# Macaron stages of an eight-core transformer block: new tables of slots for the parts of a tile

**Profiler page.** One profiled execution on the slowest core, in us unless ns is written; L12 is line 12 of the kernel. 1 busy time (PEld: TensorE's weight loads), 2 busy tenths in 40 slices (PEclk: granted clock), 3 DMA queues, 4 the chain that ended last, 5 costly groups with the idle time before them and its releaser, 6 DMA issues. The chain is left out here.

```text
span 973.5 us, 28555 instructions; the slowest of 8 cores (964.6 to 973.5 us)
## 1 busy us (share of the span) xinstructions
PE 835.1 (86%) x9821; PEld 672.1 (69%) x9821; DVE 841.2 (86%) x2974; ACT 790.0 (81%) x2463; POOL 682.0 (70%) x823
## 2 busy tenths in 40 slices
PE   2799999999999999998667946899989998999885
PEld 1477877878777877877545634677767777777665
DVE  6899999999999999997258857899999999999961
ACT  3489999999999999999437834798889889988971
POOL 4788888888888888785410008788888888885650
PEclk9999999999999999999868987899999999999995
DMA  7421322332323332312000017212523233231110
GB/s 202 112 79 51 93 76 73 94 70 77 86 61 94 85 84 73 84 44 51 1 17 1 2 33 190 55 51 68 138 56 102 64 105 89 56 90 53 34 31 6
DMA packets 52682, 68.84 MB, mean 71 GB/s; under 512 B 16829, under 2 KB 37178, under 8 KB 52538
## 3 DMA queue, kind: packets, MB, share of 16 engines
q1 hardware_dynamic: 52538, 67.01, 26.6%
HBM read 35.34 MB, written 0.20 MB: 37 GB/s over the span
## 5 line engine op out<-in xcount | busy, mean ns | idle before, releaser
L639 ACT ACTIVATE f_pr<-f_pr,f_mn 128x96 f32<-128x96 f32 x672 | 244.5, 369 | 17.2 <-DVE f_mn L746 15.3
L548 POOL TENSOR_TENSOR f_qk<-f_qk,f_swap 128x512 f32<-128x512 f32 x168 | 214.3, 1281 | 23.3 <-DVE f_swap L712 23.3
L746 DVE CUSTOM_DVE_ANT_0 f_pr<-f_psS,mask,f_norms 128x96 f32<-128x96 f32 x672 | 176.2, 311 | 3.4 <-PE f_psS L837 2.4
L558 POOL TENSOR_TENSOR f_pr<-f_pr,f_rden 128x384 f32<-128x384 f32 x168 | 136.0, 827 | 36.9 <-DVE f_rden L752 36.7
L817 PE MATMUL f_psQ<-w_high,f_xs_high 128*128 128x512 f32 x252 | 124.1, 492 | 29.8 <-DVE f_swap L712 15.0
L639 ACT ACTIVATION_READ_ACCUMULATOR f_pr<-f_pr,f_mn 128x1 f32 x672 | 130.0, 193 | 0.0
L708 DVE TENSOR_TENSOR f_qk<-f_psQ,f_tabs 128x512 f32<-128x512 f32 x168 | 115.1, 685 | 9.1 <-ACT f_sq L618 8.9
L554 POOL TENSOR_TENSOR f_qk<-f_qk,f_norms 128x512 f32<-128x512 f32 x84 | 87.6, 1043 | 46.8 <-DVE f_norms L738 45.0
L712 DVE TENSOR_TENSOR f_swap<-f_psQ,f_tabs 128x512 f32<-128x512 f32 x168 | 114.6, 682 | 3.3 <-POOL f_qk L548 0.6
L618 ACT ACTIVATE f_sq<-f_psQ 128x512 f32<-128x512 f32 x168 | 96.9, 587 | 18.8 <-PE f_psQ L817 16.3
L845 PE MATMUL f_psTP<-eye,f_pr 128*96 128x128 f32 x672 | 104.9, 279 | 6.3 <-ACT f_prT L646 4.3
(11 more groups left out here) (131 smaller groups left out, 1861.6 us busy)
## 6 DMA issues: line engine op xcount, KB each, us to landing
f_v_half<-f_v SPq DMA_DIRECT2D x42, 384.0 KB, 5.0
f_v_half<-f_v SPq DMA_DIRECT2D x42, 256.0 KB, 3.7
f_wstage<-in_L_ffn_Wqkv SPq DMA_DIRECT2D x24, 384.0 KB, 5.3
f_wstage<-in_L_ffn_Wqkv SPq DMA_DIRECT2D x15, 512.0 KB, 6.4
f_wo<-in_L_ffn_Wo SPq DMA_DIRECT2D x12, 512.0 KB, 5.9
f_w<-in_L_ffn_W SPq DMA_DIRECT2D x12, 341.0 KB
f_v_half<-f_v SPq DMA_DIRECT2D x30, 128.0 KB, 2.7
f_qk<-in_L_ffn_Wqkv SPq DMA_DIRECT2D x6, 256.0 KB, 8.5
```

The costliest lines, as they stand in the source:

```text
L548: nc.gpsimd.tensor_tensor(chunk, chunk, swap[:, k % 2, :], ALU.add).then_inc(rot_ready, 1)
L558: nc.gpsimd.tensor_tensor(group, group, rden[:, 4 * k:4 * k + 4].unsqueeze(2).broadcast_to([P, 4, KEYS]), ALU.mult).then_inc(p_ready, 1)
L639: last = nc.scalar.activation(pr[:, hd, :], pr[:, hd, :], ACT.Exp, scale=-1.0, bias=mn[:, hd:hd + 1], accum_out=row_sum[:, hd:hd + 1])
L746: last = nc.vector.tensor_tensor_reduce(pr[:, hd, :], S[e][:, k % SU * KEYS:(k % SU + 1) * KEYS], const["mask"][:, int(t == 0), :], norms[ ...
```

**Old kernel.**

| what | TensorE | VectorE | ScalarE | GpSimd |
|---|---|---|---|---|
| busy over the span, us | 835.1 (86%) | 841.2 (86%) | 790.0 (81%) | 682.0 (70%) |
| busy in the first macaron stage, 30 to 446 us | 388.09 | 400.04 | 384.53 | 352.32 |
| busy between the stages, 446 to 600 us | 110.06 | 95.61 | 87.57 | 36.81 |
| busy in the second, 625 to 950 us | 292.62 | 300.80 | 287.76 | 256.94 |

**Computes.**

```python
def attn_layer(x, Wqkv, qs, ksc, Wo):
    q, k, v = jnp.split(x @ Wqkv, 3, -1)          # 16 heads of 64
    q = l2norm(q) * qs
    k = l2norm(k) * ksc
    q = q * cos * scale + rotate_half(q) * sin * scale
    k = k * cos * inv + rotate_half(k) * sin * inv
    return local_attention(q, k, v) @ Wo          # window 32, looks one window back

def ffn_layer(x, g, bln, W1, b1, W2, b2):
    xn = (x - mu) / jnp.sqrt(var + 1e-05) * g + bln
    a, gate = jnp.split(xn @ W1 + b1, 2, -1)
    return a * jax.nn.gelu(gate, approximate=False) @ W2 + b2

for i in range(6):
    x = attn_layer(shift_tokens(x), ...) + x
    x = ffn_layer(shift_tokens(x), ...) + x

x = x + 0.5 * stack(layernorm(x))
x = x + alibi_attention(layernorm(x))             # 16 heads of 8, 512 keys
x = x + 0.5 * stack(layernorm(x))
```

**Change tried.** Both tables of PIPELINE are replaced, for four tiles (TPS) and for three (WT). The mean distance between the starts of two tiles goes from 17.05 to 17.38 units in the first, and stays at 18.5 in the second. No operation, operand, buffer or wait is touched. The numbers of one engine may be shifted against those of another, since each list is sorted alone.

```diff
@@ -118,138 +118,138 @@
...
 PIPELINE = {
-    TPS: ([0.0000, 16.8736, 33.9433, 50.9987, 67.9880, 85.0633, 102.0026, 119.1030, 136.1116, 153.1867, 170.2600,
...
-        ("in", 0): {"PE": 0.0000, "ACT": 4.8150, "DVE": 1.4649},
...
-        ("rotate", 0): {"DVE": 4.3726, "POOL": 8.9777},
...
-        ("rotate", 1): {"DVE": 5.3576, "POOL": 13.3446},
...
-        ("norm", 0): {"DVE": 13.7947, "ACT": 20.3252},
...
-        ("qkv", 2): {"PE": 4.8353, "ACT": 10.4572},
...
-        ("kn", 1): {"POOL": 30.0845},
-        ("qkv", 4): {"PE": 9.1350, "DVE": 17.9706},
...
-        ("rot", 2): {"PE": 29.2793, "ACT": 35.5790},
...
-        ("nrm", 1): {"POOL": 42.2705},
...
-        ("nrm", 2): {"POOL": 48.5755},
...
-        ("pt", 0): {"PE": 39.7669, "ACT": 45.7176},
...
-        ("pv", 1): {"PE": 51.5149},
...
-        ("ot", 1): {"DVE": 53.1864},
-        ("wo", 0): {"PE": 54.6232, "DVE": 55.7011},
-        ("shift", 0): {"PE": 56.1283, "POOL": 61.6025, "DVE": 57.3767},
-        ("stats", 0): {"DVE": 58.1279, "POOL": 63.6229},
-        ("xnT", 0): {"PE": 59.9823, "ACT": 67.7991},
...
-        ("out", 0): {"PE": 67.5188, "DVE": 68.1884},
...
+    TPS: ([0.000000, 17.226648, 34.684349, 51.977936, 69.281698, 86.736850, 104.225415, 121.479575, 138.961547,
...
+        ("in", 0): {"PE": 3.333061, "ACT": 8.001119, "DVE": 0.000000},
...
+        ("rotate", 0): {"DVE": 3.744200, "POOL": 10.176463},
...
+        ("rotate", 1): {"DVE": 4.520962, "POOL": 16.280510},
...
+        ("norm", 0): {"DVE": 12.771545, "ACT": 25.672358},
...
+        ("qkv", 2): {"PE": 9.340685, "ACT": 12.568639},
...
+        ("kn", 1): {"POOL": 34.929385},
+        ("qkv", 4): {"PE": 15.443463, "DVE": 16.023225},
...
+        ("rot", 2): {"PE": 34.562658, "ACT": 37.698352},
...
+        ("nrm", 1): {"POOL": 41.879298},
...
+        ("nrm", 2): {"POOL": 51.636059},
...
+        ("pt", 0): {"PE": 42.569193, "ACT": 46.457061},
...
+        ("pv", 1): {"PE": 55.739187},
...
+        ("ot", 1): {"DVE": 52.431455},
+        ("wo", 0): {"PE": 58.649646, "DVE": 56.316657},
+        ("shift", 0): {"PE": 59.799594, "POOL": 59.373749, "DVE": 57.139378},
+        ("stats", 0): {"DVE": 57.782522, "POOL": 65.569068},
+        ("xnT", 0): {"PE": 64.327462, "ACT": 69.476269},
...
+        ("out", 0): {"PE": 71.322700, "DVE": 67.662028},
...
-    WT: ([0.0000, 18.4773, 36.9547, 55.4320, 73.9093, 92.3182, 110.8640, 129.3413, 147.8187, 166.2933, 184.7733,
...
-        ("in", 0): {"PE": 0.5769, "ACT": 0.3933, "DVE": 0.0000},
...
-        ("rotate", 0): {"DVE": 4.1108, "POOL": 7.2359},
...
-        ("rotate", 1): {"DVE": 4.1109, "POOL": 12.4005},
...
-        ("norm", 0): {"DVE": 8.5605, "ACT": 9.8872},
...
-        ("qkv", 2): {"PE": 6.3160, "ACT": 7.5316},
...
-        ("kn", 1): {"POOL": 19.1864},
-        ("qkv", 4): {"PE": 12.2934, "DVE": 17.6162},
...
-        ("rot", 2): {"PE": 20.0219, "ACT": 20.9273},
...
-        ("nrm", 1): {"POOL": 28.0393},
...
-        ("nrm", 2): {"POOL": 33.7486},
...
-        ("pt", 0): {"PE": 25.6502, "ACT": 27.6456},
...
-        ("pv", 1): {"PE": 41.1738},
...
-        ("ot", 1): {"DVE": 41.5722},
-        ("wo", 0): {"PE": 43.6432, "DVE": 44.2476},
-        ("shift", 0): {"PE": 46.6471, "POOL": 46.8248, "DVE": 45.2072},
-        ("stats", 0): {"DVE": 45.6002, "POOL": 48.8645},
-        ("xnT", 0): {"PE": 48.0596, "ACT": 49.3795},
...
-        ("out", 0): {"PE": 55.5250, "DVE": 54.0213},
...
+    WT: ([0.000000, 18.692823, 36.990443, 55.567442, 73.970327, 92.473451, 110.786310, 129.353332, 147.847101,
...
+        ("in", 0): {"PE": 5.190811, "ACT": 0.000000, "DVE": 0.945039},
...
+        ("rotate", 0): {"DVE": 3.592841, "POOL": 5.917608},
...
+        ("rotate", 1): {"DVE": 4.874160, "POOL": 11.840338},
...
+        ("norm", 0): {"DVE": 12.612666, "ACT": 13.816491},
...
+        ("qkv", 2): {"PE": 12.121253, "ACT": 10.427561},
...
+        ("kn", 1): {"POOL": 19.054841},
+        ("qkv", 4): {"PE": 16.337096, "DVE": 17.698247},
...
+        ("rot", 2): {"PE": 25.159667, "ACT": 19.734745},
...
+        ("nrm", 1): {"POOL": 27.583527},
...
+        ("nrm", 2): {"POOL": 33.735048},
...
+        ("pt", 0): {"PE": 32.556002, "ACT": 31.918375},
...
+        ("pv", 1): {"PE": 46.997354},
...
+        ("ot", 1): {"DVE": 40.938867},
+        ("wo", 0): {"PE": 48.749059, "DVE": 45.436504},
+        ("shift", 0): {"PE": 49.500030, "POOL": 44.683705, "DVE": 46.514853},
+        ("stats", 0): {"DVE": 48.221275, "POOL": 47.012257},
+        ("xnT", 0): {"PE": 52.660041, "ACT": 52.091561},
...
+        ("out", 0): {"PE": 58.976939, "DVE": 54.457922},
...
```

More of the change, by code:

```diff
@@ L120 @@
 PIPELINE = {
-    TPS: ([0.0000, 16.8736, 33.9433, 50.9987, 67.9880, 85.0633, 102.0026, 119.1030, 136.1116, 153.1867, 170.2600,
-         187.3745, 204.4540, 221.5540, 238.4787, 255.5816, 272.6513, 289.6555, 306.5920, 323.6608, 340.7878,
-         357.8399, 374.8075, 392.0775], {
-        ("in", 0): {"PE": 0.0000, "ACT": 4.8150, "DVE": 1.4649},
-        ("qkv", 0): {"PE": 0.9274, "ACT": 6.9601},
-        ("rotate", 0): {"DVE": 4.3726, "POOL": 8.9777},
-        ("squares", 0): {"DVE": 4.5541},
-        ("qkv", 1): {"PE": 0.9275, "ACT": 9.0266},
-        ("rotate", 1): {"DVE": 5.3576, "POOL": 13.3446},
-        ("squares", 1): {"DVE": 8.2148},
-        ("norm", 0): {"DVE": 13.7947, "ACT": 20.3252},
-        ("newton", 0): {"DVE": 18.5599},
-        ("kn", 0): {"POOL": 22.5631},
-        ("qkv", 2): {"PE": 4.8353, "ACT": 10.4572},
[L135 to L139, removed]
-        ("kn", 1): {"POOL": 30.0845},
-        ("qkv", 4): {"PE": 9.1350, "DVE": 17.9706},
-        ("qkv", 5): {"PE": 13.5462, "DVE": 15.0387},
-        ("rot", 0): {"PE": 21.4877, "ACT": 27.2705},
-        ("rot", 1): {"PE": 23.5934, "ACT": 29.5000},
-        ("rot", 2): {"PE": 29.2793, "ACT": 35.5790},
[L146 to L157, removed]
-        ("nrm", 1): {"POOL": 42.2705},
[L159 to L162, removed]
-        ("nrm", 2): {"POOL": 48.5755},
[L164 to L168, removed]
-        ("pt", 0): {"PE": 39.7669, "ACT": 45.7176},
-        ("pv", 0): {"PE": 44.3241},
-        ("pt", 1): {"PE": 42.2892, "ACT": 48.9392},
-        ("pv", 1): {"PE": 51.5149},
-        ("ot", 0): {"DVE": 48.2796},
-        ("pt", 2): {"PE": 45.2894, "ACT": 51.7269},
-        ("pt", 3): {"PE": 49.4046, "ACT": 53.8994},
-        ("ot", 1): {"DVE": 53.1864},
-        ("wo", 0): {"PE": 54.6232, "DVE": 55.7011},
-        ("shift", 0): {"PE": 56.1283, "POOL": 61.6025, "DVE": 57.3767},
-        ("stats", 0): {"DVE": 58.1279, "POOL": 63.6229},
-        ("xnT", 0): {"PE": 59.9823, "ACT": 67.7991},
-        ("gate", 0): {"PE": 61.1432, "ACT": 67.9725},
-        ("lin", 0): {"PE": 62.6019, "DVE": 65.6309},
-        ("out", 0): {"PE": 67.5188, "DVE": 68.1884},
-        ("split", 0): {"POOL": 20.3526},
-        ("tables", 0): {"POOL": 20.2112},
-    }),
@@ L187 @@
-    WT: ([0.0000, 18.4773, 36.9547, 55.4320, 73.9093, 92.3182, 110.8640, 129.3413, 147.8187, 166.2933, 184.7733,
-         203.2507, 221.7280, 240.2053, 258.6827, 277.1600, 295.6373, 313.9853], {
-        ("in", 0): {"PE": 0.5769, "ACT": 0.3933, "DVE": 0.0000},
-        ("qkv", 0): {"PE": 2.0429, "ACT": 3.7441},
-        ("rotate", 0): {"DVE": 4.1108, "POOL": 7.2359},
-        ("squares", 0): {"DVE": 6.5933},
-        ("qkv", 1): {"PE": 2.0430, "ACT": 3.7442},
-        ("rotate", 1): {"DVE": 4.1109, "POOL": 12.4005},
-        ("squares", 1): {"DVE": 8.0170},
-        ("norm", 0): {"DVE": 8.5605, "ACT": 9.8872},
-        ("newton", 0): {"DVE": 11.1752},
-        ("kn", 0): {"POOL": 14.9326},
-        ("qkv", 2): {"PE": 6.3160, "ACT": 7.5316},
[L200 to L206, removed]
-        ("kn", 1): {"POOL": 19.1864},
-        ("qkv", 4): {"PE": 12.2934, "DVE": 17.6162},
-        ("qkv", 5): {"PE": 16.4782, "DVE": 16.0918},
-        ("rot", 0): {"PE": 14.7424, "ACT": 14.4895},
-        ("rot", 1): {"PE": 17.3593, "ACT": 17.7368},
-        ("rot", 2): {"PE": 20.0219, "ACT": 20.9273},
[L213 to L224, removed]
-        ("nrm", 1): {"POOL": 28.0393},
[L226 to L229, removed]
-        ("nrm", 2): {"POOL": 33.7486},
[L231 to L235, removed]
-        ("pt", 0): {"PE": 25.6502, "ACT": 27.6456},
-        ("pv", 0): {"PE": 31.7488},
-        ("pt", 1): {"PE": 29.1405, "ACT": 29.1134},
-        ("pv", 1): {"PE": 41.1738},
-        ("ot", 0): {"DVE": 32.6539},
-        ("pt", 2): {"PE": 35.3039, "ACT": 35.6713},
-        ("pt", 3): {"PE": 37.1465, "ACT": 38.4715},
-        ("ot", 1): {"DVE": 41.5722},
-        ("wo", 0): {"PE": 43.6432, "DVE": 44.2476},
-        ("shift", 0): {"PE": 46.6471, "POOL": 46.8248, "DVE": 45.2072},
-        ("stats", 0): {"DVE": 45.6002, "POOL": 48.8645},
-        ("xnT", 0): {"PE": 48.0596, "ACT": 49.3795},
-        ("gate", 0): {"PE": 49.7277, "ACT": 49.6550},
-        ("lin", 0): {"PE": 53.2040, "DVE": 51.9297},
-        ("out", 0): {"PE": 55.5250, "DVE": 54.0213},
-        ("split", 0): {"POOL": 1.1553},
```

(127 more changed lines are left out.)

**Outcome.** New time over old: 0.966, so faster.

The kernel took 941.43 us (median, 938.99 us the lowest) where the kernel before took 972.81 us beside it: ratio 0.966, 95% interval 0.963 to 0.970, so 31 us less. The forecast was 965 us, between 951 and 980 us. In some runs, here one of four at 1020 us, the cores of one die had a lower clock: ratios leave such runs out, and a median that contains one is up to 1.4 us higher for it (without the run at 1020 us it is 940.08 us, 33 us less than before).

What follows compares the result with a forecast made beforehand. The prediction took both macaron stages as bounded by four nearly full in-order engines, VectorE most. From 974.7 us it took 8.5 us for the second stage and 2 us for the first: about 965 us, 8 in 10 between 951 and 980 us.

Steps and rivals of the forecast that it cites:

- VectorE's busy time as a floor: First stage: VectorE is busy 400.04 of 416 us, so any order could return at most about 16 us.
- The term of 2 us: First stage: small xnT wait (5.6 us), VectorE's wait in the part in covered; little to win, 2 us taken.
- VectorE's wait for ScalarE in the part in: First stage: VectorE's wait of 4.9 us in the part in gets s3 as cover.
- the slow side (986 us): First stage: late kn1 delays rot2, half a microsecond in 23 distances, second stage returns nothing; slower by over 0.5%: 0.20.
- 0.5 us a tile, 8.5 us: Second stage: engines give back only about 0.5 us a tile, over 17 distances 8 to 9 us.
- The wait of TensorE ahead of the transpose xnT: Second stage: TensorE's wait for GpSimd's normalised rows, 1.33 us each of 16 times, goes almost wholly.
- the discount from 1.33 to 0.5 us a tile: Second stage: of the 1.33 us wait only about 0.5 returns, as VectorE's work is some 18.2 of 19.7 us.
- 974.7 - 8.5 - 2: Whole kernel: 974.7 us less 8.5 us for the second stage and 2 us for the first, about 965 us.

**Why the prediction was wrong.**

The change made the kernel 3.4% faster (by the ratio), 972.8 to 941.4 us, where 965 us was forecast. The direction was right and the second stage was sized right; the first stage was not.

- **The main cause.** The first of the two stages gives 21.6 of the 31 us: its step from tile to tile fell from 17.95 to 17.01 us, the mean of its 23 distances. Before, a loop between GpSimd and VectorE set that step. GpSimd worked 11.43 us without a wait from its part of stats to the end of the last rotate operation. VectorE's small newton operations were held until that end. VectorE then needed 6.40 us to its own next stats, for which GpSimd waited. With nothing but VectorE's copy ot1 moved ahead of newton in the kernel before, so that it fills the time of the hold, the step fell to 17.55 us and the kernel to 962.9 us: 0.40 of the 0.94 us a tile. The rest is idle time of VectorE, which the other changes in the lists take away: on core 0, between 100 and 400 us, it was 0.62 us a tile before, 0.75 with ot1 moved alone and 0.23 after. After the change VectorE's own round sets the step: 0.6 us more work a tile on it cost 0.65 us a tile (958.2 us), while the same work in the kernel before cost 0.03 us (975.8 us).

- **The step that failed: VectorE's busy time as a floor.** The prediction said that VectorE was busy 400.04 of 416 us in the first stage, so that no order could return more than about 16 us, and it took 2 us for the stage; 21.6 us were measured. The 400 us contained holds. Two newton operations lasted 557 and 508 ns and last 193 and 192 ns after; norm, still held after the change, grew by 0.13 us; together 0.55 us a tile less. On core 0 VectorE's busy share between 100 and 400 us, times the step there, is 17.72 us a tile before (289.81 / 300 x 18.34) and 17.07 after (295.99 / 300 x 17.30). The bound was broken by work that the prediction took for fixed. The term of 2 us failed by itself too, as the prediction read the waits in the table as the costs. It saw VectorE's wait for ScalarE in the part in, and rightly that scores would cover it, but took 4.9 us for its worth; with ot1 moved alone that wait was 7.0 us in 300 us, and after the change it is gone. The link that closed the loop, GpSimd holding VectorE, is no wait in the table at all.

- **kn1, read with the wrong sign.** The prediction saw as the danger that GpSimd's kn1 (the scaling of half of k), now behind the second rotate operation and nrm2 (the scaling of probabilities), would come late, worth half a microsecond a tile on the slow side (986 us). With that one part moved back ahead of them in the new kernel the step went from 17.01 to 17.68 us and the time to 957.8 us. nrm2 was the urgent one: TensorE's transpose pt2 waits for it, the product lin stands behind pt2, and VectorE stood still ahead of lin for 13.1 us in 300.

- **The second stage: total right, one step not.** The prediction took 0.5 us a tile, 8.5 us; measured 0.53 us, 9.0 us. With the second stage's lists put back alone the kernel took 951.2 us. The wait of TensorE ahead of the transpose xnT was to go almost wholly; on core 0 it fell from 1.36 to 0.89 us a tile. The chain to it moved from the projection to VectorE's rotate, scores and squares ahead of stats. That the total fitted was in part luck: only a third of the wait went, and the discount from 1.33 to 0.5 us a tile came from VectorE's busy share, not from the chain. Which change in the second stage's lists brings its gain was not tested.

- **The sum.** 974.7 - 8.5 - 2 is 964.2 us, put down as about 965; that slip changes nothing.

- **No list carries the first stage alone.** In the new kernel, the first stage's list of VectorE put back gave 17.78 us a tile (from a single run), GpSimd's 17.71, TensorE's 17.27. With only VectorE's and GpSimd's lists new it was 17.56. The losses with one list put back (0.77 + 0.70 + 0.26 us) add to more than the 0.94 us gained, so they can't be read as shares. ScalarE's list was not tried alone, and which parts of the lists make up the last 0.54 us between 17.55 and 17.01 us is known only for kn1.

**What to carry to other kernels.**

Before an engine's busy time is taken as the least that a stage can need, compare the durations of its equal operations: where small ones on SBUF vary by several times (here 192 to 1204 ns) and end with an operation of GpSimd, part of the busy time is waiting, and another order can take it out. To learn whether a busy engine is the limit, add a known piece of work to it: here 0.6 us a tile cost its whole length in the new kernel (0.65 us) and almost nothing in the old one (0.03 us), though VectorE was busy over 96% of the time in both. The place of the added work counts: in the old kernel it lay outside the loop. In interleaved in-order lists an operation is to be judged by what stands behind its consumer in the consumer's list, as kn1 and nrm2 show: one GpSimd operation of 1.04 us ahead of the wrong one cost 0.67 us a tile.
